# Projection weights in long runs, weight sums without GpSimd, another order of sweeps and copies, and early loads for the down projection

## The edit

1. wq, wk, wv and wo come from the host by slices, so that each partition's part of a load is one run of 32 KB instead of 16 runs of 2 KB.
2. In attention the sums are on ScalarE (126 of 210 pieces) and VectorE (84); 30 pieces of the down weights move to the gate/up steps, where their sums now take steps 0 to 21, and the 64 down jobs the steps after them, two in odd and one in most even ones.
3. The gate/up sweeps go a1, c5, a6, b, a7, c3, a4 instead of a1, b, a6, c5, a7, c3, a4; the corner of b moves behind the weight shares on VectorE.
4. On ScalarE the copies 1 and 2 come together, before sums and down pieces, behind two SiLUs and ahead of the third.
5. The staging ring has four buffers until the first down job, then three.
6. h is stored so that one load of a tile reads one run of 4 KB per partition; 16 tiles of the first group are loaded in four transfers into `xform` space as the last sweeps let go of it; ScalarE alone rounds the first group, and in later groups `hold` of `pair[3]` comes before any rounding.

```diff
-A_DOWN = 48
+A_DOWN = 18
-    return "ppppssssvv"[a * 7 % 10]
+    return "ssssssvvvv"[a * 7 % 10]
...
-SWEEPS = ("a1", "b", "a6", "c5", "a7", "c3", "a4")
+SWEEPS = ("a1", "c5", "a6", "b", "a7", "c3", "a4")
...
+def job_count(st):
+    if st <= NA:
+        return 0
+    if st % 2:
+        return 2 if st < NS - 1 else 1
+    more = NS + 1 - sum(1 + m % 2 for m in range(NA + 1, NS))
+    return 2 if st - NA <= 2 * more else 1
...
+def stage_slot(r):
+    return r % 4 if r < R4 else (r - R4) % 3
...
+    hx = tuple(at(65536 + 4096 * k, 1024, F32) for k in range(16))
...
 # TensorE, gate/up step
             sweep("a1", A, True)
+            t.wait_ge(v_wf, 6 * q + 3)
+            if st:
+                t.wait_ge(v_rd, 3 * (st - 1) + 3)
+            sweep("c5", pair[3], True)
+            t.wait_ge(v_wf, 6 * q + 4)
+            t.wait_ge(s_cp, 3 * st + 1)
+            sweep("a6", A, False)
             if st:
                 t.wait_ge(v_rd, 3 * (st - 1) + 1)
             sweep("b", pair[2], True)
-            t.wait_ge(v_wf, 6 * q + 4)
-            t.wait_ge(s_cp, 3 * st + 1)
-            sweep("a6", A, False)
-            if st:
-                t.wait_ge(v_rd, 3 * (st - 1) + 3)
-            sweep("c5", pair[3], True)
...
 # VectorE, gate/up step
-            corner(st, 0, 0, B, 2, 1)
             for j in down_jobs(st - 1)[1:]:
                 down_share(j)
...
                 combine(st + 1)
+            corner(st, 0, 0, B, 4, 1)
             corner(st, 2, 1, A, 5, 2)
...
 # VectorE, h of the down projection
-                if by_scalar(n):
-                    continue
-                v.drain()
-                for o in h_spans(j):
-                    ins = v.tensor_copy(hraw[:, o:o + 512], hint[:, o:o + 512])
-                ins.then_inc(v_hs)
...
 # ScalarE, gate/up step
-            keep(st, 1, A, 3)
             if st % 2:
                 silu(n, 2, 2)
                 silu(n, 1, 3)
-            if st < NA:
-                for k in down_pieces(st)[:(ND + 1) // 2]:
-                    absum_down(k)
-            for j in down_jobs(st)[:1]:
-                d_piece(j, 0)
-            keep(st, 2, pair[3], 4)
+            keep(st, 1, A, 3)
+            keep(st, 2, pair[3], 2)
             if st % 2:
                 silu(n, 3, 4)
             if st < NA:
-                for k in down_pieces(st)[(ND + 1) // 2:]:
+                for k in down_pieces(st):
                     absum_down(k)
-            for j in down_jobs(st)[:1]:
-                d_piece(j, 1)
-            for j in down_jobs(st)[1:]:
+            for j in down_jobs(st):
                 d_piece(j, 0)
                 d_piece(j, 1)
...
 # ScalarE, down
             hold(r, 0, pair[0], 1)
+            hold(r, 3, pair[3], 2)
             if ahead:
                 h_half(32 * g + 32, 32 * g + 40)
-            hold(r, 3, pair[3], 2)
+            hold(r, 1, pair[0], 4)
             if ahead:
                 h_half(32 * g + 40, 32 * g + 48)
-            hold(r, 1, pair[0], 4)
-            if ahead:
-                h_half(32 * g + 48, 32 * g + 56)
             hold(r, 2, pair[2], 5)
             if ahead:
-                h_half(32 * g + 56, 32 * g + 64)
+                h_half(32 * g + 48, 32 * g + 64)
...
 # GpSimd
-            slot = wsl[k % 4]
-            g.dma_start(slot.rearrange("p (c o) -> p c o", o=512), src).then_inc(d_w[k], 16)
-        w_load(0, wk_d.ap().rearrange("(c p) o -> p c o", p=128))
+            g.dma_start(wsl[k % 4], src).then_inc(d_w[k], 16)
+        w_load(0, wk_d.ap())
...
-            for a in pieces_of(u):
-                if engine_of(a) == "p":
-                    absum(a)
...
+        for k in range(4):
+            g.wait_ge(t_p, 7 * (NS - 1) + FREED[k])
+            for b in range(4):
+                g.wait_ge(d_h[b], 16 * 22)
+            g.dma_start(at(65536 + 16384 * k, 4096, F32), h_d.ap()[:, (5 + 4 * k) * 1024:(9 + 4 * k) * 1024]
+                        ).then_inc(d_hx[k], 16)
```

More of the change, by code:

```diff
@@ L245, with h_ring @@
 ND = 5
+FREED = tuple(SWEEPS.index(k) + 1 for k in ("a1", "b", "c3", "a4"))
 NA = -(-(128 - A_DOWN) // ND)
+def job_count(st):
[5 more added lines that the diff above has]
+    return 2 if st - NA <= 2 * more else 1
 def down_jobs(st):
-    return range(-(-max(st - NA - 1, 0) * NS // (NS - NA - 1)), -(-max(st - NA, 0) * NS // (NS - NA - 1)))
+    first = sum(job_count(m) for m in range(st))
+    return range(first, first + job_count(st))
 def down_pieces(st):
     return range(A_DOWN + ND * st, min(A_DOWN + ND * st + ND, 128))
[L258 to L267, removed]
+def h_ring(n):
+    return n if n < 5 else n - 16
 def pieces():
@@ L286, with stage_before, stage_fill @@
 PIECE = pieces()
+assert NA % 2 == 0 and down_jobs(NS - 1).stop == NS
+R4 = PIECE["d", 0, 0]
+def stage_slot(r):
+    return r % 4 if r < R4 else (r - R4) % 3
+def stage_before(r):
+    if r < R4:
+        return r - 4 if r >= 4 else None
+    return r - 3 if r >= R4 + 3 else [m for m in range(R4) if m % 4 == (r - R4) % 3][-1]
+def stage_fill(r):
+    return sum(stage_slot(m) == stage_slot(r) for m in range(r + 1))
 def build_nc():
@@ L292, in build_nc @@
     x_d = nc.dram_tensor("x", [T, D], F32, kind="ExternalInput")
[L293 to L296, removed]
+    wq_d = nc.dram_tensor("wqP", [128, DC * D], F32, kind="ExternalInput")
+    wk_d = nc.dram_tensor("wkP", [128, DC * KV], F32, kind="ExternalInput")
+    wv_d = nc.dram_tensor("wvP", [128, DC * KV], F32, kind="ExternalInput")
+    wo_d = nc.dram_tensor("woP", [128, DC * D], F32, kind="ExternalInput")
     wg_d = nc.dram_tensor("wgP", [128, 128 * 1024], F32, kind="ExternalInput")
@@ L341, in build_nc @@
     ut = tuple(at(178176 + 4096 * k, 1024, F32) for k in range(3))
-    stg = tuple(at(190464 + 4096 * k, 1024, F32) for k in range(3))
+    stg = tuple(at(190464 + 4096 * k, 1024, F32) for k in range(4))
     wtmp = at(202752, 2048, I16)
@@ L437, in build_nc @@
         S("v_msh"), S("t_av"), S("v_of"), S("s_ln"), S("s_linv"), S("p_ao"), [S("d_aT0"), S("d_aT1")])
-    d_p, s_abs, v_abs, p_abs = [S("d_p%d" % k) for k in range(A_SLOT)], S("s_abs"), S("v_abs"), S("p_abs")
+    d_p, s_abs, v_abs = [S("d_p%d" % k) for k in range(A_SLOT)], S("s_abs"), S("v_abs")
     v_wred, d_wred, d_wrow, t_wsum, v_wscl = S("v_wred"), S("d_wred"), S("d_wrow"), S("t_wsum"), S("v_wscl")
@@ L453, in build_nc @@
     d_g0, s_g0 = S("d_g0"), S("s_g0")
-    d_st, s_pc, v_wj, v_wd, d_wdq = [S("d_st%d" % k) for k in range(3)], S("s_pc"), S("v_wj"), S("v_wd"), S("d_wdq")
+    d_st, s_pc, v_wj, v_wd, d_wdq = [S("d_st%d" % k) for k in range(4)], S("s_pc"), S("v_wj"), S("v_wd"), S("d_wdq")
     v_wf, t_p, s_cp, v_rd = S("v_wf"), S("t_p"), S("s_cp"), S("v_rd")
@@ L460, in build_nc @@
     t_rm, v_hm, v_f, t_fT, v_fT, d_fT = S("t_rm"), S("v_hm"), S("v_f"), S("t_fT"), S("v_fT"), S("d_fT")
-    d_fb, d_hs, v_hs, v_hf = [S("d_fb0"), S("d_fb1")], [S("d_hs%d" % k) for k in range(5)], S("v_hs"), [S("v_hf%d" % k) for k in range(4)]
+    d_fb, d_hs, d_hx, v_hf = [S("d_fb0"), S("d_fb1")], [S("d_hs%d" % k) for k in range(5)], [S("d_hx%d" % k) for k in range(4)], [S("v_hf%d" % k) for k in range(4)]
     v_hm0, s_hs = S("v_hm0"), S("s_hs")
@@ L790, in pe @@
             sweep("a1", A, True)
-            t.wait_ge(v_wf, 6 * q + 2)
+            t.wait_ge(v_wf, 6 * q + 3)
+            if st == 0:
+                t.wait_ge(v_xf, 4)
+            if st:
+                t.wait_ge(v_rd, 3 * (st - 1) + 3)
+            sweep("c5", pair[3], True)
+            t.wait_ge(v_wf, 6 * q + 4)
+            if st == 0:
+                t.wait_ge(v_xf, 5)
+            t.wait_ge(s_cp, 3 * st + 1)
+            sweep("a6", A, False)
             if st == 0:
@@ L1058, in dve @@
         v.wait_ge(s_abs, SCALAR_PIECES)
[L1059 to L1063, removed]
         v.drain()
@@ L1237, in h_round @@
                 n = 32 * g + j
-                v.wait_ge(d_hs[n % 5], 16 * (n // 5 + 1))
-                v.tensor_tensor(h_int(j), hst[n % 5].rearrange("p (c h t) -> p c h t", c=2, h=2),
+                if 5 <= n < 21:
+                    v.wait_ge(d_hx[(n - 5) // 4], 16)
+                else:
+                    v.wait_ge(d_hs[h_ring(n) % 5], 16 * (h_ring(n) // 5 + 1))
+                v.tensor_tensor(h_int(j), (hx[n - 5] if 5 <= n < 21 else hst[h_ring(n) % 5]).rearrange("p (c h t) -> p c h t", c=2, h=2),
                                 fbg.rearrange("p (h t) -> p h t", h=2).unsqueeze(1).broadcast_to([128, 2, 2, 256]),
                                 ALU.mult).then_inc(v_hm0)
-                if by_scalar(n):
-                    continue
-                v.drain()
-                for o in h_spans(j):
-                    ins = v.tensor_copy(hraw[:, o:o + 512], hint[:, o:o + 512])
-                ins.then_inc(v_hs)
         def h_form(g, k, part):
@@ L1425, in w_piece @@
                 s.wait_ge(t_p, 7 * (q - 1))
-            s.wait_ge(d_st[r % 3], 16 * (r // 3 + 1))
```

(67 more changed lines are left out.)

24 lines of the change are left out of this document (6 added, 18 removed).

## What the kernel has to compute

```python
def _quant_weight(w):
    scale = jnp.mean(jnp.abs(w)) + EPS
    return jnp.clip(jnp.round(w / scale), -1.0, 1.0), scale
def _quant_act(x):
    s = jnp.max(jnp.abs(x), axis=-1, keepdims=True) / 127.0 + EPS
    return jnp.clip(jnp.round(x / s), -128.0, 127.0), s
def _qlinear(x, w):
    wq, ws = _quant_weight(w)
    xq, xs = _quant_act(x)
    return jnp.einsum('bsi,oi->bso', xq, wq) * xs * ws
# attention: q = x@wq (32 heads of 64), k, v = x@wk, x@wv (8 heads), rope on q and k,
# causal softmax, out @ wo, all 2048 x 2048 but wk, wv (2048 x 512)
# ffn: gate and up 2048 -> 8192, down 8192 -> 2048
gate = jax.nn.silu(_qlinear(x, w_gate))
up = _qlinear(x, w_up)
ffn = _qlinear(gate * up, w_down)
# layer
xn = _layernorm(x, axis=-1)
y = x + attn(xn, wq, wk, wv, wo) + ffn(xn, w_gate, w_up, w_down)
```

## The kernel as it stood

| | |
|---|---|
| time, median of 3 | 4408.58 us (4404.07 to 4833.63) |
| profiled execution | 4432.86 us, span 4431.3 us, slowest of 8 cores (4365.3 to 4431.3 us) |
| TensorE busy | 3899.2 us, 88% |
| VectorE busy | 2689.4 us, 61% |
| ScalarE busy | 1932.8 us, 44% |
| GpSimd busy | 1725.8 us, 39% |
| gate/up matmuls (L778) | 1572.0 us, 87.6 us idle before them |
| down matmuls (L869) | 803.8 us, 93.9 us idle before them |
| first link of the chain | load of wk, 37.19 us |
| GpSimd's three operations of a sum (L1787, L1789, L1791), 96 times each | 348.0, 225.6 and 225.7 us |

### Profiler output for the unedited kernel

One profiled execution on the slowest core, in us unless ns is written; L12 is line 12 of the kernel. 1 busy time (PEld: TensorE's weight loads), 2 busy tenths in 40 slices (PEclk: granted clock), 3 DMA queues, 4 the chain that ended last, 5 costly groups with the idle time before them and its releaser, 6 DMA issues.

```text
span 4431.3 us, 62685 instructions; the slowest of 8 cores (4365.3 to 4431.3 us)
## 1 busy us (share of the span) xinstructions
PE 3899.2 (88%) x21078; PEld 1628.9 (37%) x21078; DVE 2689.4 (61%) x2964; ACT 1932.8 (44%) x2246; POOL 1725.8 (39%) x1153
## 2 busy tenths in 40 slices
PE   4878877888888899999889999999999679898998
PEld 2434322222222234444334444444444324343443
DVE  5635567777878832455447888878888653333330
ACT  3522366666777730255544545555455211111210
POOL 3754428988999930011112222322233212111210
PEclk8989999999999999999999999999999889999999
DMA  8447854444444438578756776676666588898975
GB/s 168 108 98 195 229 104 139 151 142 149 158 155 148 153 120 269 187 224 219 201 168 210 207 213 197 210 205 203 213 205 194 179 229 238 224 255 218 267 189 142
DMA packets 271899, 829.00 MB, mean 187 GB/s; under 512 B 58690, under 2 KB 95716, under 8 KB 250980
## 3 DMA queue, kind: packets, MB, share of 16 engines
q1 hardware_dynamic: 195652, 623.63, 47.2%
q0 software_dynamic: 75936, 201.36, 17.6%
HBM read 690.65 MB, written 155.21 MB: 191 GB/s over the span
## 4 chain that ended last, share of the span: by engine, by line
PE 44%; DVE 19%; DMA 17%; issue 8%; DVEq 6%; ACT 3%; POOL 1%; POOLq 0%; ACTq 0%; SPq 0%
PE pair L778 13%; PE pair L869 12%; DMA arena<-h_s 6%; DVE mx L963 4%; DMA wdq_s<-arena 4%; PE pair L610 4%; PE pair L758 4%; DVE mx L968 2%; PE pair L680 2%; DMA arena<-wuP 2%; PE pair L665 2%; PE pair L684 2%; DVE arena L1143 2%; PE pair L633 2%; PE pair L622 1%
## 5 line engine op out<-in xcount | busy, mean ns | idle before, releaser
L778 PE MATMUL pair<-arena 128*128 128x512 f16 x7168 | 1572.0, 381 | 87.6 <-ACT arena L1454 57.8
L778 PEld LDWEIGHTS pair<-arena 128*128 128x128 f16 x7168 | 699.9, 98 | 959.3 <-issue 137.4
L869 PE MATMUL pair<-arena 128*128 128x512 fp8e4 x3584 | 803.8, 387 | 93.9 <-ACT arena L1497 35.2
L1413 ACT ACTIVATE arena<-arena,zerov,wsinv 128x1024 int16<-128x1024 f32 x384 | 468.1, 1235 | 758.1 <-PE pair L778 286.2
L1349 ACT ACTIVATE arena<-pair 128x1024 bf16<-128x1024 f32 x544 | 551.0, 1021 | 213.3 <-PE pair L669 210.4
L869 PEld LDWEIGHTS pair<-arena 128*128 128x128 f16 x3584 | 353.6, 99 | 543.8 <-issue 140.8
L963 DVE TENSOR_REDUCE mx<-pair 128x2 f32<-128x1024 f32 x384 | 463.9, 1222 | 135.5 <-PE pair L633 130.2
L1823 POOL TENSOR_TENSOR arena<-arena 128x1024 f32<-128x1024 f32 x96 | 245.1, 2553 | 681.0 <-DVE arena L1155 681.0
L1155 DVE TENSOR_TENSOR arena<-pair,arena 128x1024 f32<-128x1024 f32 x192 | 234.3, 1220 | 289.0 <-PE pair L778 224.0
L610 PE MATMUL pair<-arena 128*128 128x512 bf16 x1536 | 369.1, 396 | 43.7 <-ACT arena L1336 25.9
L1810 POOL DMA_DIRECT2D h_s<-arena x128 | 81.3, 635 | 710.1 <-DVE arena L1136 610.2
(11 more groups left out here) (143 smaller groups left out, 4384.5 us busy)
## 6 DMA issues: line engine op xcount, KB each, us to landing
arena<-wgP SPq DMA_DIRECT2D x256, 512.0 KB, 5.0
arena<-wuP SPq DMA_DIRECT2D x256, 512.0 KB, 5.8
arena<-wdT SPq DMA_DIRECT2D x256, 512.0 KB, 5.7
arena<-wdq_s SPq DMA_DIRECT2D x112, 1024.0 KB, 7.9
h_s<-arena POOLq DMA_DIRECT2D x128, 512.0 KB, 7.0
arena<-h_s POOLq DMA_DIRECT2D x128, 512.0 KB, 12.9
arena<-x SPq DMA_DIRECT2D x32, 1024.0 KB, 7.7
y<-arena SPq DMA_DIRECT2D x16, 1024.0 KB, 9.7
```

Source lines behind the costliest of these rows:

```text
L778: ins = t.matmul(dst[:, e * 512:(e + 1) * 512], w[:, c * 128:(c + 1) * 128], x[:, c * 1024 + e * 512:c * 1024 + (e + 1) * 512], start=firs ...
L869: ins = t.matmul(dst[:, e * 512:(e + 1) * 512], h[:, cc * 256 + e * 128:cc * 256 + (e + 1) * 128], wdb[m % 3][:, c * 512:(c + 1) * 512], s ...
L1413: return s.activation(out, src, AF.Identity, bias=zerov[:], scale=scale)
```

## A guess before measuring

TensorE was taken as the bound, busy 88% of the span, leaving about 530 us idle to win. Projections -50, attention +15, gate/up -45, down -20 and -25 sum to -125, 4284 us, stated as 4290; 4235 to 4360 us in 8 of 10.

## On the chip

Slower: a run takes 1.2% more time than it did.

The changed kernel takes 4471.37 us (median of 5 runs, 4461.53 to 4847.06), the kernel before 4408.58 us (median of 5, 4396.24 to 4833.63). The ratio is 1.0122, with a 95% interval of 1.0071 to 1.0172: slower by 1.2%. In some executions one die or both got a lower clock; the ratios leave them out, and for that reason one experiment rests on a single run.

What follows compares the result with a forecast made beforehand.

Steps and rivals of the forecast that it cites:

- Gate and up, -45 expected: Gate/up: half taken back of TensorE's waits for ScalarE's copies (57.8 us) and VectorE's corners (29.8 us), -45 us.
- the risk: Gate/up: c5 needs the third corner of the step before after two sweeps (7 us) instead of four.
- The first half of the argument: Gate/up: copies now come before down sums and down pieces, cutting TensorE's 57.8 us of waits for ScalarE; within the -45.
- The second half: Gate/up: sweep b comes later, cutting TensorE's 29.8 us of waits for VectorE's corners; within the -45.
- The rival named in the prediction: Gate/up: VectorE, with 64 down jobs in fewer steps, brings the third corner late, 158 us, 4440 us; no separate chance.
- Projections, -50 expected: Projections: a sixteenth of the descriptors removes most of GpSimd's 55.8 us halts and some of the first load's wait, -50 us.
- Attention, +15 expected: Attention: added sums give VectorE an estimated 44 us more, a third shows, +15; taking GpSimd's sums away releases nothing.
- Down, -45 expected: Down projection: two gains, -20 and -25 us, from 51 us idle at its start and 56 us after 3720 us.
- -20 at the start: Down projection's start, 51 us idle: sixteen tiles of h are in place early, -20 us.
- -25 after it: Down after 3720 us, 56 us idle: VectorE no longer rounds those tiles, two holds stand ahead of rounding, -25 us.

## Looking back

### Why the prediction was wrong

Forecast were 4290 us, 4235 to 4360, and a faster kernel with a chance of 0.70; it takes 4471.37 us and is slower by 1.2%. The error is one step above all: gate and up were given a gain of 45 us and lost 86. The main cause is one store on GpSimd's queue that the new order of sweeps made late: with that store put ahead of the operation it stood behind, and nothing else altered, all 86 us came back.

**Gate and up, -45 expected, +86 measured: the main cause.** The prediction gave back half of TensorE's waits for ScalarE's copies and VectorE's corners, because the copies come earlier in ScalarE's program and sweep b later. It named the risk, that c5 now needs the third corner after two sweeps instead of four, but took a late corner as a matter of VectorE's load alone and gave it no cost beyond the half it left out. The traces of all 8 cores (medians, us; some 12 us of other waits are left out) show where the 86 us are. Store ahead is the changed kernel with the one store moved, old order the changed kernel with the sweeps in their former order:

| gate and up | before | after | store ahead | old order |
|---|---|---|---|---|
| waits for ScalarE's copies | 29.9 | 12.9 | 11.2 | 15.9 |
| waits for VectorE's corners | 40.7 | 114.2 | 65.0 | 61.6 |
| matmuls busy | 1568.7 | 1598.1 | 1565.2 | 1571.1 |
| whole stage | 1652.6 | 1738.6 | 1653.1 | 1660.6 |

The first half of the argument held in its direction: the waits for copies fell, and steps without down jobs take 24.6 us instead of 25.7. But it was priced from the slowest core, where these waits were 57.8 us; five of the other seven had less than 30 us, and the median gained 17 us.

The second half failed. The mechanism is on GpSimd. Sweep b as the fourth makes the first corner late; GpSimd's program has the gate scaling, which waits for that corner, ahead of the store of the second down job; the store leaves 7.7 us after the job is done; VectorE stands still for 5 us at the next job, whose buffer the store must first empty; the third corner and then c5 come late. The Trainium skill ("PSUM — Partial Sum Buffer", "Engine vs sequencer instructions") says that GpSimd's queue is strictly first in, first out; the trace agrees, with the store issued at 2977.56 us for a job that ended at 2969.8. TensorE then also has a lower granted clock (0.97 instead of 1.00 from 2600 to 3400 us), and its matmuls are 29 us longer.

With that one store put ahead of the scaling, and the order of sweeps, jobs and corners kept, gate and up went from 1738.6 to 1653.1 us and the kernel to 0.9949 of the time before. With the old order of sweeps instead they took 1660.6 us (0.9906), and the new order alone in the old kernel made it slower (1.0137).

Even so the forecast gain of 45 us isn't there: with the store ahead, gate and up are as long as before. What the copies gave back (19 us) is lost to corners, for which TensorE waits 65.0 us instead of 40.7. With the old order of sweeps it waits about as long (61.6 us), so the order is not the reason; that 64 jobs are done in 41 steps instead of 47 may be, but no run shows it.

**The rival named in the prediction came near in time for a partly wrong reason.** It said that VectorE, with 64 jobs in fewer steps, would bring the third corner 2.5 us late in each of 63 steps, 4440 us. The third corner was late, but VectorE stood waiting for the store while it was. With the jobs spread over 47 steps about 30 us came back, and VectorE's wait for stores hardly changed (103.4 us from 2600 to 3400 us, 111.3 in the changed kernel); that fewer steps then have a second job, 17 instead of 23, fits this and was not tried apart. With the third corner moved ahead of the job on VectorE the kernel took 4472.25 us, in a single run.

**Projections, -50 expected, +14 measured.** Sixteen times fewer runs were taken to remove most of GpSimd's 55.8 us of halts. They fell only to 40.2 us, far less than in proportion. And the long runs hold up small transfers of the other queue, a cost that the sum didn't have. The first weight load landed after 22.2 us instead of 37.2, but a 1 MB load of the second tile of x beside it took 47.9 us instead of 14.0, and the masks 46.0 us instead of 9.8, so that TensorE began at 50.4 us instead of 19.5. First the kernel before, then the changed one:

```profile
arena<-x SPq DMA_DIRECT2D x1, 1024.0 KB, 14.0
arena<-maskT SPq DMA_DIRECT2D x1, 32.0 KB, 9.8
```
```profile
arena<-x SPq DMA_DIRECT2D x1, 1024.0 KB, 47.9
arena<-maskT SPq DMA_DIRECT2D x1, 32.0 KB, 46.0
```

At the end the same happens beside wo: a store of q took 18.50 us, 6.97 us before, and TensorE waited 19.27 us for the eviction behind it instead of 7.73 (L952 and, before, L934):

```profile
532.27 1.01 PE L622 MATMUL pair<-arena,identb 128*128 128x512 bf16 x2 [7.73 <-DVE arena L934]
```
```profile
551.19 1.01 PE L640 MATMUL pair<-arena,identb 128*128 128x512 bf16 x2 [19.27 <-DVE arena L952]
```

With wq, wk and wv alone back in short runs the start was prompt (x again in 14 us), the halts were 64.7 us, and attention began no sooner: the longer halts took back roughly what the start had won, and wo in long runs still held the q stores up (TensorE waited 17.7 to 20.3 us on three cores). The Trainium skill ("DMA: Bandwidth & Descriptors", "Queues, rings and completion order") says that a DMA engine goes round its queues packet by packet, a whole packet at a time. No run here shows the order of the packets; that small transfers wait behind long ones, 47.88 us for 1 MB, agrees with it.

**Attention, +15 expected, -17 measured.** The sums added to VectorE cost what was counted (84 of 1.21 us instead of 48), but taking the sums from GpSimd was given no gain, and it had one: two small operations of VectorE on the way to each row shift took 665 and 472 ns in the kernel before and 186 and 196 ns in the changed one. The same is seen inside the kernel before: of the 53 operations of the first kind, the 8 that met no operation of GpSimd took 185 ns, the other 45 took 750 ns on average and up to 1945. Over 53 pairs that is 40 us of VectorE's time. That this is what turned a loss of 15 us into a gain of 17 is an argument from these rows; no run put the sums back on GpSimd alone. The Trainium skill ("SBUF — State Buffer", "SBUF: two separate sides") says that VectorE and GpSimd share a pair of ports by an exclusive lock, which a VectorE operation in a 2-port mode, or with two inputs from SBUF, has to take; the trace agrees in that the work that went from GpSimd shortened these operations by 479 and 276 ns.

First the kernel before, then the changed one, VectorE's groups from 600 to 1580 us:

```profile
L978 DVE TENSOR_SCALAR arena<-mfin 128x8 bf16<-128x8 f32 x53 | 35.2, 665 | 4.6 <-issue 0.7
L980 DVE SCALAR_TENSOR_TENSOR arena<-mfin,arena 128x8 bf16<-128x8 f32 x53 | 25.0, 472 | 4.3 <-issue 0.4
```
```profile
L998 DVE SCALAR_TENSOR_TENSOR arena<-mfin,arena 128x8 bf16<-128x8 f32 x55 | 10.8, 196 | 4.1
L996 DVE TENSOR_SCALAR arena<-mfin 128x8 bf16<-128x8 f32 x55 | 10.2, 186 | 4.2
```

**Down, -45 expected (-20 at the start, -25 after it), -14 measured.** After the start it went as argued in part: from 3664 us on, TensorE's waits for the holds, 35.2 us in 3 waits before, are gone, and waits for ScalarE's rounding, 23.0 us in 6, stand in their place:

```profile
PE pair L869 <- ACT arena L1497: 35.2, 3, 16.8
```
```profile
PE pair L887 <- ACT arena L1508: 23.0, 6, 8.1
```

The start got worse: the first matmul comes 44.7 us after the first transpose of the stage instead of 20.7. The four large loads of h were taken to be early. They are not: GpSimd has them behind its last stores, issues all four at once, and the last store of h queues behind their 8 MB, while the first five tiles wait for that store. From GpSimd's timeline of the changed kernel (L1834 the large loads, L1789 the last store, L1828 the first tiles):

```profile
3567.78 2.21 POOL L1834 DMA_DIRECT2D arena<-h_s  x4
3570.45 0.73 POOL L1789 DMA_DIRECT2D h_s<-arena  x1 [0.45 <-issue]
3609.67 1.09 POOL L1828 DMA_DIRECT2D arena<-h_s  x2 [38.50 <-DMA h_s<-arena]
```

With the last store and the first five tiles put ahead of the large loads, the store landed in 8 us and the first matmul came after 29.8 us, but the stage won only 4 us in all (878.7): once started, TensorE stood still more often, on core 4 for 11.1 us at the down weights' loads instead of 3.7.

### What to carry to other kernels

When a producer is moved later, follow every engine's program, not only the engines that compute: anything that stands behind its consumer in a queue moves with it, and here a store that had nothing to do with the change cost 86 us. Before a wait is priced, read it on more than the slowest core: the waits for copies were 57.8 us there and 29.9 us in the median. An "early" load is early only if its place in the issuing engine's program is, and a store or a small load that the next stage waits for belongs ahead of large loads. Engines that look idle or off the path can still slow the one on it.

### What the runs showed of the hardware that was not expected

- GpSimd's halts between rope operations beside a weight load are 40.2 us in sum with 128 runs of 32 KB in each load, and 55.8 to 64.7 us with 2 KB runs: not in proportion to the number of runs. What sets them was not tried.
- A load on GpSimd's queue in 32 KB runs made a 1 MB load of SyncE's queue take 47.88 us (14.01 us beside the same weight in 2 KB runs) and a 128 KB store 18.50 us (6.97 us).
- Beside GpSimd's sums, VectorE's operations on 8 elements per partition took 665 ns on average, and 186 ns in the kernel without these sums; its reductions from PSUM took 1222 ns in both kernels.
